# Reordering the preparation of weights and first pieces in a two-layer graph-attention kernel

## The edit

The counts that engines wait for follow the order in which chunk halves are split (`W_ORDER`), and TensorE waits for one step of the chunks that a product reads, no longer for whole chunks. `CHUNKS` interleaves the halves of two chunks in unit 0 and sets the halves in units 15 and 16 further apart. For the first two pairs of rows, VectorE makes the four sums of one pair and GpSimd those of the other, and 14 places (before: 9) hold their split pieces. Of the second layer, chunks 14 and 15 land in places of operands of the unit before that have been used. Loads are reordered to suit.

```diff
-        W_SLOT = (0, 1, 2, 3, 4, 5, 6, 0, 1) + (0, 1, 2, 0, 0, 0, 0, 1, 2)
+        W_SLOT = (0, 1, 2, 3, 4, 5, 6, 0, 1) + (0, 1, 2, 0, 0, 5, 6, 0, 1)
...
-        first_ring = ([pieces_of(m_flat[i // 2][:, (i % 2) * H:(i % 2 + 1) * H]) for i in range(4)]
-                      + [ring[:, 0], ring[:, 1], ring[:, 2], pieces_of(stage_flat[:, 2048:2048 + H])]
-                      + [pieces_of(stage_flat[:, 1024:1024 + H]), ring[:, 0], ring[:, 1], ring[:, 2]]
-                      + [pieces_of(stage_flat[:, 2048:2048 + H]), ring[:, 0], ring[:, 1], ring[:, 2]])
+
+        bc_flat = [a_bc[:].bitcast(F16), b_bc[:].bitcast(F16)]
+        first_ring = [pieces_of(t) for t in (
+            m_flat[0][:, 0:H], m_flat[0][:, H:2 * H], m_flat[1][:, 0:H], m_flat[1][:, H:2 * H],
+            bc_flat[0][:, 0:H], bc_flat[0][:, H:2 * H], bc_flat[1][:, 0:H], bc_flat[1][:, H:2 * H],
+            stage_flat[:, 1024:1024 + H], stage_flat[:, 2048:2048 + H])]
+        first_ring += [ring[:, 0], ring[:, 1], ring[:, 2], pieces_of(mask_flat.bitcast(F16)[:, 0:H]),
+                       ring[:, 0], ring[:, 1]]
 
         ps_a = ctx.enter_context(nc.psum_tensor("ps_a", [P, 2, 512], F32))
...
-            0: {0: (2, 0), 1: (2, 1), 3: (3, 0), 5: (3, 1), 7: (4, 0), 9: (4, 1), 11: (5, 0), 13: (5, 1),
-                14: (6, 0), 15: (6, 1), 16: (7, 0), 17: (7, 1), 18: (8, 0), 19: (8, 1)},
-            NGROUP - 1: {13: (9, 0), 14: (9, 1), 16: (10, 0), 17: (10, 1), 18: (11, 0), 19: (11, 1),
-                         22: (12, 0), 25: (12, 1), 33: (13, 0), 34: (13, 1)},
-            NGROUP: {5: (14, 0), 6: (14, 1), 11: (15, 0), 12: (15, 1), 16: (16, 0), 17: (16, 1),
-                     18: (17, 0), 19: (17, 1)}}
+            -1: {0: (0, 0), 1: (1, 0), 2: (0, 1), 3: (1, 1)},
+            0: {0: (2, 0), 1: (3, 0), 2: (2, 1), 3: (3, 1), 7: (4, 0), 8: (5, 0), 9: (4, 1), 10: (5, 1),
+                13: (6, 0), 14: (7, 0), 16: (6, 1), 17: (7, 1), 18: (8, 0), 20: (8, 1)},
+            NGROUP - 1: {13: (9, 0), 15: (9, 1), 17: (10, 0), 19: (10, 1), 20: (11, 0), 22: (11, 1),
+                         25: (12, 0), 30: (12, 1), 33: (13, 0)},
+            NGROUP: {0: (13, 1), 3: (14, 0), 6: (14, 1), 8: (15, 0), 11: (15, 1), 12: (16, 0), 14: (16, 1),
+                     18: (17, 0), 20: (17, 1)}}
+        W_ORDER = [CHUNKS[n][slot] for n in sorted(CHUNKS) for slot in sorted(CHUNKS[n])]
+
+
+        def w_count(c, step):
+            return 2 * W_ORDER.index((c, step // 2)) + step % 2 + 1
+
+        def w_count_of(chunks, step):
+            return max(w_count(c, step) for c in chunks)
...
-                return 2 * i + r + 1
+                return 4 * r + i + 1 if i < 4 else 2 * i + r + 1
...
 
         def sum_count(r, i):
             k = {S1: 0, S3: 1, S2: 2, S4: 3}[i]
-            if r < 2:
-                return 2 * k + r + 1
-            return 4 * r + k + 1
+            return 4 * (r - 1 if r > 1 else 0) + k + 1
+
+        def sum_of(r):
+            return s_sum_first if r == 1 else s_sum
...
-                    sp.wait_ge(s_w_lo, 4 * W_BEFORE[c] + 4)
+                    sp.wait_ge(s_w_lo, w_count(W_BEFORE[c], 3))
...
             def transpose(n, r, i):
                 sp.wait_ge(s_lo, piece_count(r, i))
                 sp.sem_inc(s_carrier, 1)
-                if r in (2, 3) and i in (A11, A21, S2, S1):
-
-                    sp.wait_ge(s_w_lo, 4 * {A11: 4, A21: 5, S2: 6, S1: 7}[i])
+                if (r == 2 and i in (A11, A21, S2, S1)) or (r == 2 * NGROUP + 2 and i in (S2, S1)):
+
+                    if r == 2:
+                        sp.wait_ge(s_w_lo, w_count({A11: 3, A21: 4, S2: 5, S1: 6}[i], 3))
+                    else:
+                        sp.wait_ge(s_w_lo, w_count({S2: 14, S1: 15}[i], 3))
                     sp.sem_inc(s_carrier, 1)
...
             def load_adj(n, layer):
                 g = n - layer * NGROUP
                 wait(sp, s_v_lo, 8 * (n - 1) + 7)
+                if n == 0:
+                    sp.wait_ge(s_op[S1], 32)
                 sp.dma_start(mask[:], adj_rows[g]).then_inc(s_adj_in, 16)
...
-                    sp.wait_ge(s_w_lo, 4 * 16)
+                    sp.wait_ge(s_w_lo, w_count(16, 3))
...
+                if begins:
+
+                    sp.wait_ge(s_p[7], 5 * n)
+                    load_chunk(14)
+                    sp.wait_ge(s_p[3], 5 * n)
+                    load_chunk(15)
                 if has_next(n):
                     place["buf"] = 1 - par
                     load_rows(n, nl, 0)
+                if first:
+                    load_chunk(7)
                 load_adj(n, layer)
+                if first:
+                    for i in (A21, A22):
+                        sp.wait_ge(s_op[i], 32)
+                    sp.dma_start(a_bc[:], ln_a[0:1, :].broadcast_to([P, H])).then_inc(s_ab, 16)
+                    sp.dma_start(b_bc[:], ln_b[0:1, :].broadcast_to([P, H])).then_inc(s_ab, 16)
                 if begins:
-                    load_chunk(14)
+                    load_chunk(16)
...
                     for i in (A11, A12, A21, A22):
                         transpose(n, r, i)
-                        if first and i in (A12, A22):
-                            load_chunk(7 if i == A12 else 8)
-                        if begins and i == A12:
-                            load_chunk(15)
+                        if first and i == A12:
+                            load_chunk(8)
...
                     sp.wait_ge(s_av, 4 * n)
-                    load_chunk(10 if ends else 16)
-                    load_chunk(11 if ends else 17)
+                    load_chunk(10 if ends else 17)
+                    if ends:
+                        load_chunk(11)
...
                     place["pair"] = 1
                     for i in (A11, A12, A21, A22):
                         transpose(n, r + 1, i)
-                    if ends:
-                        load_chunk(13)
                     for i in (S2, S3, S1, S4):
                         transpose(n, r + 1, i)
+                if ends:
+                    load_chunk(13)
...
-            sp.dma_start(a_bc[:], ln_a[0:1, :].broadcast_to([P, H])).then_inc(s_ab, 16)
-            sp.dma_start(b_bc[:], ln_b[0:1, :].broadcast_to([P, H])).then_inc(s_ab, 16)
-            for i in range(8):
+            for r in range(2):
+                for i in (A11, A12):
+                    transpose(0, r, i)
+            load_chunk(3)
+            for r in range(2):
+                transpose(0, r, A22)
+            for i in (S2, S3, S1, S4, A21):
                 for r in range(2):
                     transpose(0, r, i)
-                if i in (A22, S3):
-                    load_chunk(3 if i == A22 else 4)
-            load_chunk(5)
-            load_chunk(6)
+                if i in (S2, S3, S1):
+                    load_chunk({S2: 4, S3: 5, S1: 6}[i])
             all_units(unit)
             load_res(UNITS - 1, 0)
...
-                pool.wait_ge(s_w_lo, 4 * c + 1)
+                pool.wait_ge(s_w_lo, w_count(c, 0))
                 nc.gpsimd.tensor_tensor(b11, b12, b11, ALU.subtract).then_inc(s_wt, 1)
 
                 nc.gpsimd.tensor_tensor(b12, b22, b12, ALU.subtract).then_inc(s_wt, 1)
 
-                pool.wait_ge(s_w_lo, 4 * c + 2)
...
 
-                chunk(0)
-                chunk(3)
+                for slot in (0, 1, 2, 3):
+                    chunk(slot)
                 tri_mask(n)
                 if has_next(n) and nl == 0:
                     x_pow(r, 0)
                     x_pow(r, 1)
-                chunk(5)
                 if before:
                     c_pow(n - 1, 0)
-                chunk(7)
+                for slot in (5, 6):
+                    chunk(slot)
                 if has_next(n):
                     h_lo(r, A11)
+                for slot in (7, 8):
+                    chunk(slot)
+                if has_next(n):
                     h_lo(r, A12)
                 if before:
                     c_pow(n - 1, 1)
...
                         h_sum(r, i)
                 if before:
                     c_pow(n - 1, 2)
-                chunk(11)
-                chunk(13)
+                for slot in (11, 12, 13):
+                    chunk(slot)
...
-                chunk(16)
+                for slot in (16, 17):
+                    chunk(slot)
                 if has_next(n):
                     h_lo(r, S4)
-                chunk(18)
+                for slot in (18, 19, 20):
+                    chunk(slot)
                 place["pair"] = 1
                 if has_next(n) and nl == 0:
...
                     h_lo(r + 1, A12)
-                chunk(22)
                 if has_next(n):
                     h_lo(r + 1, A21)
                     h_lo(r + 1, A22)
                     for i in (S1, S3, S2, S4):
                         h_sum(r + 1, i)
+                chunk(25)
                 if has_next(n):
...
             finish(nc.gpsimd.memset(block_ones[S:P, S:P], 1.0))
+            pool.wait_ge(s_lo, 4)
```

(94 more changed lines are left out.)

## The computation

```python
h = jnp.maximum(_layernorm(x), 0.0)
for l in range(2):
    m_left  = einsum('bsh,oh->bso', h, W_left[l])
    m_right = einsum('bsh,oh->bso', h, W_right[l])
    u_left  = einsum('bih,bjh->bij', h, m_left) / sqrt(768)
    u_right = einsum('bih,bjh->bij', h, m_right) / sqrt(768)
    u = u_left * triu(adj) + u_right * swapaxes(triu(adj, 1), 1, 2)
    e = exp(u) * adj
    attention = e / (sum(e, axis=2) + 1e-10)
    ctx = matmul(attention, einsum('bsh,oh->bso', h, W_lin[l]) + b_lin[l])
    h = relu((ctx - mean) / (std + 1e-3) * ln_a[l] + ln_b[l])
return x + h
```

## Where the time went without the edit

| | before |
|---|---|
| time, median of 3 | 2498.75 us (2496.1 to 2499.34) |
| profiled execution, its time | 2498.91 us |
| profiled execution, span | 2497.2 us |
| TensorE (PE) busy | 2300.2 us, 92% |
| PE weight loads busy | 1806.8 us, 72% |
| VectorE (DVE) busy | 1787.6 us, 72% |
| GpSimd (POOL) busy | 1020.7 us, 41% |
| ScalarE (ACT) busy | 934.5 us, 37% |

### One profiled run, no edit

One profiled execution on the slowest core, in us unless ns is written; L12 is line 12 of the kernel. 1 busy time (PEld: TensorE's weight loads), 2 busy tenths in 40 slices (PEclk: granted clock), 3 DMA queues, 4 the chain that ended last, 5 costly groups with the idle time before them and its releaser, 6 DMA issues.

```text
span 2497.2 us, 53384 instructions
## 1 busy us (share of the span) xinstructions
PE 2300.2 (92%) x21568; PEld 1806.8 (72%) x21568; DVE 1787.6 (72%) x3290; ACT 934.5 (37%) x1737; POOL 1020.7 (41%) x1060
## 2 busy tenths in 40 slices
PE   2699999999999999999686999999999999999996
PEld 1577777877777787777564877777787777778774
DVE  5577777777777777777675777767777776777776
ACT  3433343334333433434433334343433334343331
POOL 4643444344334434443554334334433433443320
PEclk9799999999999999999888999999999999999998
DMA  7233443443434343344443444445544454444521
GB/s 202 64 74 85 104 103 83 101 103 74 91 98 103 90 99 99 78 94 103 108 108 96 126 123 102 110 114 115 118 125 121 106 106 114 115 117 125 121 77 58
DMA packets 471191, 259.10 MB, mean 104 GB/s; under 512 B 416416, under 2 KB 420512, under 8 KB 470944
## 3 DMA queue, kind: packets, MB, share of 16 engines
q1 hardware_dynamic: 470944, 255.68, 42.3%
HBM read 104.60 MB, written 50.33 MB: 62 GB/s over the span
## 4 chain that ended last, share of the span: by engine, by line
PE 54%; DVE 26%; issue 6%; POOL 4%; ACT 4%; DMA 3%; SPq 1%; DVEq 0%; ACTq 0%; POOLq 0%
PE ps_a L1263 6%; PE ps_a L1261 6%; PE ps_a L1259 6%; PE ps_a L1273 3%; PE ps_a L1277 3%; PE ps_a L1275 3%; DVE m_lo L923 3%; DVE c_bn L1029 3%; PE ps_b L1263 3%; PE ps_b L1261 3%; PE ps_b L1259 3%; DVE z L1062 2%; DVE z L1049 2%; PE ps_b L1277 2%; PE ps_b L1273 2%
## 5 line engine op out<-in xcount | busy, mean ns | idle before, releaser
L497 POOL TENSOR_TENSOR ring<-xr,ring 128x384 f16<-128x384 f32 x496 | 484.8, 990 | 679.8 <-ACT ring L661 679.7
L1259 PE MATMUL ps_a<-hop,w_hi 128*128 128x256 f16 x2304 | 637.9, 277 | 63.1 <-DVE w_lo L864 44.0
L1261 PE MATMUL ps_a<-hop,w_hi 128*128 128x256 f16 x2304 | 637.8, 277 | 0.0
L1263 PE MATMUL ps_a<-hop,w_lo 128*128 128x256 f16 x2304 | 637.5, 277 | 0.0
L923 DVE TENSOR_TENSOR m_lo<-stage,m_hi 128x512 f16<-128x512 f32 x288 | 246.8, 857 | 158.0 <-ACT m_hi L702 158.0
L702 ACT ACTIVATE m_hi<-stage 128x512 f16<-128x512 f32 x288 | 180.7, 628 | 419.6 <-DVE stage L914 260.2
L1259 PE MATMUL ps_b<-hop,w_hi 128*128 128x256 f16 x1152 | 314.1, 273 | 0.0
L1261 PE MATMUL ps_b<-hop,w_hi 128*128 128x256 f16 x1152 | 314.0, 273 | 0.0
L1263 PE MATMUL ps_b<-hop,w_lo 128*128 128x256 f16 x1152 | 314.0, 273 | 0.0
L1259 PEld LDWEIGHTS ps_a<-hop,w_hi 128*128 128x128 f16 x2304 | 228.9, 99 | 109.9 <-issue 35.5
L661 ACT ACTIVATE ring<-xr 128x384 f16<-128x384 f32 x500 | 253.0, 512 | 86.7 <-DMA hop<-ring 86.4
(11 more groups left out here) (168 smaller groups left out, 5153.7 us busy)
## 6 DMA issues: line engine op xcount, KB each, us to landing
h_rows<-z SPq DMA_DIRECT2D x64, 384.0 KB, 3.1
xr<-h_rows SPq DMA_DIRECT2D x64, 384.0 KB, 3.9
res<-x_rows SPq DMA_DIRECT2D x64, 384.0 KB, 4.4
out<-z SPq DMA_DIRECT2D x64, 384.0 KB, 3.4
xr<-x_rows SPq DMA_DIRECT2D x62, 384.0 KB, 3.9
mask<-adj_rows SPq DMA_DIRECT2D x32, 256.0 KB, 2.7
hop<-ring SPq DMA_TRANSPOSE x505, 2.8
res<-w_chunks SPq DMA_DIRECT2D x14, 384.0 KB, 4.4
```

The lines of the kernel that those rows point to most:

```text
L497: nc.gpsimd.tensor_tensor(to[:, 1, :], piece_at(pair_rows(r), i), to[:, 0, :], ALU.subtract).then_inc(s_lo, 1)
L1259: nc.tensor.matmul(to, w_hi[:, w, k, at], h[:, k, :], start=(fresh and oo == 0 and k == 0), stop=False, skip_group_check=True)
L1261: nc.tensor.matmul(to, w_hi[:, w, k, at], h[:, HK + k, :], start=False, stop=False, skip_group_check=True)
L1263: ins = nc.tensor.matmul(to, w_lo[:, w, k, at], h[:, k, :], start=False, stop=(k == HK - 1), skip_group_check=True)
```

## A guess before measuring

TensorE was taken to set the pace, busy 294 of 300 us in the steady stretch. From 2499 us, 25 for the opening and 20 for the exchange were subtracted: 2454 us, range 2425 to 2482.

## Measured

Faster: a run takes 1.4% less time than it did.

The kernel took 2460.35 us (median of 4 runs, 2459.58 to 2461.95) against 2497.43 us of the kernel before in the same series: ratio 0.9856, 95% interval 0.9841 to 0.987, so 37 us less. The profiled execution after has a span of 2459.0 us, 38.2 us less than before.

A forecast was written before the change was run, and what follows sets the result against it.

The forecast's parts named there:

- Where it acts: Only the opening and the weights' exchange between layers, where TensorE loses 154 us together; the change can win at most that.
- The exchange, 20 us: Between the layers: halves placed apart and two landings in used operands remove much of TensorE's m_lo wait; 20 of 65 us.
- The opening's pairs of chunks: Opening: first halves of two chunks go ahead of their sums; a pair takes 15 us instead of 19.4, some 18 us.
- The early start: Opening: first matmul needs only the first step of two chunks, starting near 22 us instead of 35; 7 us counted.
- the forecast's 25 us for the opening: Opening: gain from the shorter chunk pairs, some 18 us, and the earlier first matmul, 7 us.
- The way to slower: Landings in old operands and weights' new places hold in-order queues; some 10 us more than won, 2509 us; slower 0.09.

## Afterwards

### Why the prediction was right, and which of its steps missed

The main cause of the 37 us: in two stretches, the opening and the exchange of weights, ScalarE and VectorE, working in order, no longer stand for so long behind the preparation of pieces and weights while TensorE needs what they make next. TensorE's longest wait in the exchange, for m_lo (the low half of a projection, which VectorE makes), fell from 17.5 to 6.2 us. With the exchange put back as before, all but TensorE's waits for single steps of the chunks, the kernel took 2482.32 us against 2460.35, so some 22 us are the exchange's; in the opening 19.9 us were won, read at VectorE's masking of the scores of unit 0 (141.5 us before, 121.6 after).

- **Where it acts: right.** The forecast put the gain in the opening and the exchange alone, 25 and 20 us, 2454 us in all. Measured were 19.9 and 22.7 us; other units lost 4.5 us, and the kernel took 2460.35 us.
- **The exchange, 20 us from halves set apart and two landings in used operands: right in mechanism, and near in size.** The 20 were a judgment, not worked out. The mechanism shows in TensorE's longest wait for m_lo: in unit 15 it was 17.5 us before, 6.2 after and 17.8 with the old slots; in unit 16 it was 14.0 us before, 5.3 after, 6.4 with the old slots and 15.4 with the old landings and loads as well. From masking to masking, unit 15 took 96.4 us with the old slots in place of 85.1, and unit 16 105.4 in place of 101.5; with the old landings and loads as well unit 16 took 113.4. So the slots are worth 11.3 us in unit 15 and 3.9 in unit 16, the landings with their loads 8.0. TensorE's waits by step, not counted for the exchange, were worth 4.2 us in unit 16: with waits for whole chunks it took 105.7 us. That part overlaps with the others and can't be added: where the waits by step alone were left, the two units took 209.9 us, 209.3 before.
- **The opening's pairs of chunks, 15 us in place of 19.4, four times, 18 us in all: mis-sized.** Measured after were 21.5, 15.6, 17.5 and 18.9 us (before: 21.6, 19.3, 23.8 and 18.4), so two of four pairs got shorter. With the old order of the halves back (chunks 2 to 8; chunks 0 and 1 were not tried) the masking of unit 0 came 7.8 us later, and 7.3 of these returned with chunks 6 to 8 alone. The step that failed is the one from a pair's length to the end of the stage. Chunks 6 and 7, which pay, got no shorter (18.9 us, 82.15 to 101.04; 18.4 with the old slots); they pay because chunk 6 begins one slot earlier (VectorE's first split at 83.0 us, 89.6 with the old slots), and VectorE comes to m_lo sooner. The pairs that got shorter win nothing that shows, since their second halves now stand ahead of VectorE's m_lo and of ScalarE's readings of products: ScalarE read the second p6 of unit 0 at 75.9 us with the old order and at 81.7 with the new, and TensorE's wait for the m_lo before it was 1.6 us with the old and 10.3 with the new.
- **The early start, 7 of 13 us: the right size for a wrong reason.** The first matmul came at 21.6 us (22 forecast). But with waits for whole chunks, which put it back to 35.7, ScalarE's first reading of a product came at 39.8 us in place of 39.1: the start is worth 0.7 us there. The same waits cost 7.4 us at the masking, because the linear part's first product waits for the whole of chunk 8 (first matmul 114.7 us in place of 108.7) and then runs at a mean granted clock of 0.57 from 112 to 120 us. The old order delays that same product, to 116.0 us, and both put back delay it to 119.5: the masking comes 9.9 us later, not 15.2.
- **Left out of the forecast: the first sums.** The sum did not count them. With all of them back on GpSimd behind the weights' sums, ScalarE's first reading came at 44.4 us in place of 39.1 and the masking 5.5 us later. The opening therefore falls into 9.9 us from the order with the waits by step and 10.0 us from the rest; of the rest the sums, put back alone, cost 5.5 us. If the parts of the rest add up, which no run shows, 4.5 us are left for the 14 places, the order of the loads and the new counts of chunks 0 and 1. So it is partly luck that the forecast's 25 us for the opening came near: half of the 19.9 come from what it did not count.
- **The way to slower did not come about.** The landings in old operands did not hold up the queue at a cost: units 15 and 16 became shorter by 10.2 and 12.5 us.

### What to carry to other kernels

Ahead of a cost that is counted in the length of a chain, look at what stands behind that chain in an in-order engine: a shorter chain moved ahead of a consumer's read can cost what it saves, and an earlier start is worth only what the first in-order read of its result allows (here 0.7 of 14 us). Setting the two halves of a job that waits for another engine apart, and letting transfers land early in places whose last reader is done, paid 22 us here with no less work done. Two changes that delay the same product when put back do not add up; put both back together before sharing out a gain.

### What was not expected of the hardware

VectorE and GpSimd slow each other in the opening. The chain of waits of the kernel after shows VectorE's splits of the first pieces; GpSimd's first sum starts at 13.61 us:

```profile
13.46 0.47 DVE m_hi L911
13.93 1.27 DVE m_lo L911
15.20 1.27 DVE a_bc L911
16.47 1.27 DVE b_bc L911
17.74 5.07 DVE w_lo L903 x4
```

The same operation goes from 0.47 to 1.27 us, and GpSimd's four sums take 1.17 to 1.31 us each. With the first sums back on GpSimd behind the weights' sums, GpSimd stands idle until 16.12 us and all eight splits run at about 0.5 us each; a sum of the same kind took 0.99 us there while VectorE was idle (27.01 us). The Trainium skill, in "SBUF — State Buffer", section "Who interferes with whom", says that a VectorE instruction with two SBUF inputs contends with a GpSimd instruction that reads SBUF; the rows here agree, with 0.47 against 1.27 us. So sharing sums between the two engines costs part of what it wins: VectorE needs 5.07 us for the next four weight splits, where two took 1.41 us with the sums put back, and the first matmul comes at 21.6 us in place of 17.5.

Units whose code is the same differ from run to run: from the masking of unit 0 to that of unit 14 the kernel before took 1013.7 us, the kernel after 1016.4, and the other runs 1014.2 to 1018.3. No cause was found. So the parts of the change are told apart at the maskings, where such drift has not yet gathered.
